# A relational graph layer on one core: the second part of the table stored in pieces of two units, and the last short column loaded by SyncE

**Profiler page.** One profiled execution on the slowest core, in us unless ns is written; L12 is line 12 of the kernel. 1 busy time (PEld: TensorE's weight loads), 2 busy tenths in 40 slices (PEclk: granted clock), 3 DMA queues, 4 the chain that ended last, 5 costly groups with the idle time before them and its releaser, 6 DMA issues.

```text
span 592.0 us, 11470 instructions
## 1 busy us (share of the span) xinstructions
PE 555.6 (94%) x2856; PEld 442.0 (75%) x2856; DVE 518.3 (88%) x1136; ACT 490.0 (83%) x833; POOL 403.4 (68%) x420
## 2 busy tenths in 40 slices
PE   7999999999998899999999999999999998999986
PEld 5767777777765678887878888777777777779954
DVE  4999998899940999999998899999999999999976
ACT  4877777666677998989897999998998999999874
POOL 1400477777777777777777777777777777777773
PEclk9999999999999899999999999999999999999999
DMA  9988789999999222222222222222222222222221
GB/s 238 322 327 356 283 273 351 376 330 343 341 374 336 59 53 53 56 54 54 55 55 55 56 51 56 56 53 56 72 53 72 56 56 70 55 68 57 55 73 48
DMA packets 40877, 85.96 MB, mean 145 GB/s; under 512 B 9787, under 2 KB 21289, under 8 KB 40806
## 3 DMA queue, kind: packets, MB, share of 16 engines
q1 hardware_dynamic: 24780, 56.83, 25.5%
q0 software_dynamic: 13120, 26.90, 18.6%
q10 hardware_dynamic: 2906, 1.45, 0.9%
HBM read 32.16 MB, written 52.98 MB: 144 GB/s over the span
## 4 chain that ended last, share of the span: by engine, by line
PE 40%; POOL 21%; issue 14%; ACT 12%; DMA 9%; DVE 3%; SPq 1%; ACTq 0%; POOLq 0%; DVEq 0%
PE psum L849 17%; PE psum L798 7%; POOL hT_lo L523 6%; PE psum L800 6%; PE psum L799 5%; DMA table<-stage 5%; POOL hT_hi L523 5%; POOL ring L523 5%; POOL w_lo L523 5%; ACT m_hi L663 5%; ACT w_hi L673 4%; ACT stage L638 3%; DVE m_lo L1208 2%; PE psum L856 1%; DMA x_sb<-in_x 1%
## 5 line engine op out<-in xcount | busy, mean ns | idle before, releaser
L1220 DVE TENSOR_SCALAR sel<-iota,src_abs 128x588 fp32r<-128x588 uint16 (+34 forms) x278 | 262.5, 944 | 0.6 <-issue 0.6
L523 POOL DMA_INDIRECT ring<-table,row_idx x162 | 155.5, 960 | 49.4 <-issue 47.3
L849 PE MATMUL psum<-sel,m_hi 128*128 128x512 f32 (+47 forms) x652 | 163.3, 344 | 22.6 <-DVE m_lo L1208 17.4
L638 ACT ACTIVATE stage<-psum,rstd 128x1024 f32<-128x1024 f32 x100 | 111.3, 1116 | 52.5 <-PE psum L800 42.8
L849 PEld LDWEIGHTS psum<-sel,m_hi 128*128 128x128 f32 x652 | 100.1, 189 | 71.2 <-DVE m_lo L1208 62.8
L849 PE MATMUL psum<-sel,m_lo 128*128 128x512 f32 (+47 forms) x652 | 149.7, 323 | 0.0
L673 ACT ACTIVATE w_hi<-iota,src_abs 128x588 fp32r<-128x588 uint16 (+30 forms) x138 | 121.9, 883 | 22.8 <-PE psum L849 21.8
L523 POOL DMA_INDIRECT ring<-table,ring_idx x104 | 100.2, 964 | 59.1 <-issue 30.8
L676 ACT ACTIVATE w_hi<-w_hi,one 128x588 fp32r<-128x588 f32 (+30 forms) x138 | 122.6, 888 | 4.5
L1208 DVE SCALAR_TENSOR_TENSOR m_lo<-ring,wgt,m_hi 128x128 fp32r<-128x128 f32 x266 | 85.7, 348 | 42.7 <-ACT m_hi L663 40.2
L849 PEld LDWEIGHTS psum<-sel,m_lo 128*128 128x128 f32 x652 | 105.1, 191 | 7.5
(11 more groups left out here) (131 smaller groups left out, 560.1 us busy)
## 6 DMA issues: line engine op xcount, KB each, us to landing
table<-stage SPq DMA_DIRECT2D x96, 512.0 KB, 4.6
w_lo<-table SPq DMA_DIRECT2D x768, 0.5 KB
ring<-table,row_idx POOLq DMA_INDIRECT x162, 3.4
ring<-in_L_gnn_weight_relation SPq DMA_DIRECT2D x4, 512.0 KB, 7.6
ring<-table,ring_idx POOLq DMA_INDIRECT x104
out<-x_sb ACTq DMA_DIRECT2D x5, 256.0 KB
x_sb<-in_x SPq DMA_DIRECT2D x2, 512.0 KB, 7.2
table<-stage SPq DMA_DIRECT2D x4, 256.0 KB, 3.9
```

Of the source, the lines that this page charges most:

```text
L523: nc.gpsimd.indirect_dma_start(out=row_of(c), out_offset=None, in_=from_rows, in_offset=bass.IndirectOffsetOnAxis(ap=indices[:, c:c + 1], ...
L638: nc.scalar.activation(stage[:, u % STAGE, 0:n * FEAT], prod_of(u), ACT.Copy, scale=rstd[:, g:g + 1]).then_inc(prod_copied, 1)
L849: last = nc.tensor.matmul(acc[:, a:e], part[:, c % MRING, :], chosen[:, a - lo:e - lo], start=False, stop=False, skip_group_check=True)
L1220: return nc.vector.tensor_scalar(sel[:, slot, 0:hi - lo].rearrange("p (t c) -> p t c", c=third), some, src_abs[:, c:c + 1], None, ALU.is_e ...
```

**Starting point.**

| what | value |
|---|---|
| median of 3 runs | 592.64 us |
| the profiled execution | 593.8 us, span 592.0 us |
| PE, DVE, ACT, POOL busy | 94%, 88%, 83%, 68% |
| L523, all indirect gathers | 410, 0.94 us each |
| from 130 to 180 us | 30 units stored, DMA share 0.99, 359 GB/s |
| last gather of POOL | starts at 582.6 us, 0.95 us |
| ACT waiting for a gather (L663), 540 us to the end | 7.4 us in 6 waits |
| the 73 stores from 60.5 us on, issue to landing | median 4.9 us |

**Computes.**

```python
# x (3125,128); src, dst, edge_type (53125,); edge_weight (53125,);
# weight_relation (32,128,128); root (128,128)
h   = maximum(layernorm(x), 0)
tab = einsum('nd,rdo->rno', h, weight_relation)      # 32 x 3125 rows of 128
msg = tab[edge_type, dst] * edge_weight[:, None]
out = x + segment_sum(msg, src, 3125) + h @ root
```

**Patch.** Units 0 to 15 are stored as before. From unit 16 on a store is issued only behind every second unit and takes both (1 MB, two neighbouring places of `stage`, 8 KB in each of 128 rows). Two new semaphores, one for each pair of places, count those stores, and the copy of unit u waits, from unit 20 on, for the pair store that held its place. Column 415, of which only 5 edges are real, is no longer gathered by GpSimd: SyncE loads its 5 rows, and it is added right behind column 411 instead of last. The last 6 columns, not 4, are added in the other orientation, and VectorE writes the selection matrices of some of them ahead of time.

```diff
+TWO_FROM, TWO = 16, 2
-TURNED_COLS, LAST_GROUPS = 4, 3
+TURNED_COLS, LAST_GROUPS = 6, 3
+LAST_ADD_LAG = 3
...
+END_COL, LAST_POOL_COL = COLS - 1, COLS - 2
+END_EDGES, END_FROM = EDGES - END_COL * P, 2 * PART
+END_POS = LATE_COLS[-1] + 1
+COL_AT = list(range(END_POS)) + [END_COL] + list(range(END_POS, END_COL))
...
+    early_sel = [c for c in range(turned_from + 1, COLS) if c in dve_cols]
+    early_sel_at = [turned_from - 2 + k for k in range(len(early_sel))]
...
+        def table_stored(eng, count):
+            for s in range(STAGE):
+                eng.wait_ge(stored[s], 16 * len(range(s, TWO_FROM, STAGE)))
+            for s in range(STAGE // TWO):
+                eng.wait_ge(two_stored[s], 16 * len(range(TWO_FROM + TWO * s, count, STAGE)))
...
                 sp.wait_ge(prod_copied, u + 1)
                 used = P if g < FULL_GROUPS else STORE_TAIL
-                sp.dma_start(table_nodes[g * P:g * P + used, t0 * FEAT:(t0 + n) * FEAT],
-                             stage[0:used, u % STAGE, 0:n * FEAT]).then_inc(stored[u % STAGE], 16)
+                if u < TWO_FROM:
+                    sp.dma_start(table_nodes[g * P:g * P + used, t0 * FEAT:(t0 + n) * FEAT],
+                                 stage[0:used, u % STAGE, 0:n * FEAT]).then_inc(stored[u % STAGE], 16)
+                elif u % TWO == TWO - 1:
+                    t1 = units[u - 1][0]
+                    sp.dma_start(table_nodes[g * P:g * P + used, t1 * FEAT:(t0 + n) * FEAT],
+                                 stage[0:used, u % STAGE - 1:u % STAGE + 1, :].rearrange("p s c -> p (s c)")
+                                 ).then_inc(two_stored[u // TWO % (STAGE // TWO)], 16)
...
+                    if r >= P * SP_COLS:
+                        p = END_FROM + r - P * SP_COLS
+                        sp.dma_start(late_rows[p:p + 1, SP_COLS, :],
+                                     table_rows[bass.ds(row, 1), :]).then_inc(end_rows_in, 16)
+                        continue
...
-                for c in range(b * BATCH, (b + 1) * BATCH):
+                for c in range(b * BATCH, min((b + 1) * BATCH, END_COL)):
...
-                if u >= STAGE:
+                if STAGE <= u < TWO_FROM + STAGE:
                     act.wait_ge(stored[u % STAGE], 16 * (u // STAGE))
+                elif u >= TWO_FROM + STAGE:
+                    act.wait_ge(two_stored[u // TWO % (STAGE // TWO)], 16 * ((u - TWO_FROM) // STAGE))
...
-                    if c in dve_cols:
+                    if c in dve_cols and c not in early_sel:
...
+                    if c in early_sel_at:
+                        k = early_sel_at.index(c)
+                        dve.wait_ge(col_summed, last_wide + 1)
+                        select_column(COL_AT[early_sel[k]], k, *window[early_sel[k]],
+                                      EARLY_SEL_AT).then_inc(turned_sel_ready, 1)
```

More of the change, by code:

```diff
@@ L125 @@
 LOADS = 16
+END_COL, LAST_POOL_COL = COLS - 1, COLS - 2
+END_EDGES, END_FROM = EDGES - END_COL * P, 2 * PART
+assert 0 < END_EDGES <= PART and IN_ROWS * SLOTS - EDGES == P - END_EDGES and IN_ROWS % 2 == 0
+END_POS = LATE_COLS[-1] + 1
+COL_AT = list(range(END_POS)) + [END_COL] + list(range(END_POS, END_COL))
 assert all(b % WAVES for b in LATE_BATCHES)
@@ L172, in build @@
     first_rows = table_rows[0:FIRST_ROWS, :]
-    late_idx = nc.dram_tensor("late_idx", (SP_COLS // BATCH, P, BATCH), U32, kind="Internal").ap()
-    window = windows()
+    late_idx = nc.dram_tensor("late_idx", (SP_COLS * P + END_EDGES,), U32, kind="Internal").ap()
+    by_column = windows()
+    window = [by_column[c] for c in COL_AT]
     turned_from = COLS - TURNED_COLS
@@ L214, in build @@
     dve_cols = [c for c in range(COLS) if c not in act_cols]
+    early_sel = [c for c in range(turned_from + 1, COLS) if c in dve_cols]
+    early_sel_at = [turned_from - 2 + k for k in range(len(early_sel))]
+    EARLY_SEL_AT = WIDE - LAST_GROUPS * P
+    last_wide = max(c for c, (lo, hi) in enumerate(window) if hi - lo > EARLY_SEL_AT)
+    assert len(early_sel) <= SRING and last_wide < turned_from - MRING
     from contextlib import ExitStack
@@ L264, in build @@
         act_sel = w_hi[:, 0:2 * WIDE].rearrange("p (s c) -> p s c", c=WIDE)
-        sp_idx = key[0:1, :, :].rearrange("p a c -> p (a c)")[:, 0:SP_COLS * P].bitcast(U32)
+        sp_idx = key[0:1, :, :].rearrange("p a c -> p (a c)")[:, 0:SP_COLS * P + END_EDGES].bitcast(U32)
         one = sb("one", [P, 1])
@@ L275, in build @@
         ring = sb("ring", [P, EARLY_SLOTS * FEAT])
-        H_BODIES, W_BODIES = GROUPS // BODY, RELS // BODY - -(-SP_COLS // BODY)
+        H_BODIES, W_BODIES = GROUPS // BODY, RELS // BODY - -(-(SP_COLS + 1) // BODY)
         ring_parts = [(ring[:, :], EARLY_SLOTS // BODY)]
@@ L335, in late_of @@
         def late_of(c):
-            return LATE_COLS.index(c) if c in LATE_COLS else None
+            return SP_COLS if c == END_COL else LATE_COLS.index(c) if c in LATE_COLS else None
         def fewer(c):
@@ L344, in missing @@
         def missing(c):
-            return fewer(c) + 16 * (c == COLS - BATCH)
+            return fewer(c) + 16 * BATCH * (c // BATCH == END_COL // BATCH)
         def prod_of(u):
@@ L391, in build @@
         stored = [sem(f"stored{s}") for s in range(STAGE)]
+        two_stored = [sem(f"two_stored{s}") for s in range(STAGE // TWO)]
         late_ready = sem("late_ready")
@@ L414, in build @@
         late_rows_in = [sem(f"late_rows_in{k}") for k in range(SP_COLS // BATCH)]
+        end_rows_in = sem("end_rows_in")
+        turned_sel_ready = sem("turned_sel_ready")
         out_stored = sem("out_stored")
@@ L475, in _ @@
                     for k, b in enumerate(LATE_BATCHES):
-                        sp.dma_start(late_idx[k], row_idx[:, b * BATCH:(b + 1) * BATCH]).then_inc(late_idx_out, 16)
+                        sp.dma_start(late_idx[k * P * BATCH:(k + 1) * P * BATCH].rearrange("(p s) -> p s", s=BATCH),
+                                     row_idx[:, b * BATCH:(b + 1) * BATCH]).then_inc(late_idx_out, 16)
+                    sp.dma_start(late_idx[SP_COLS * P:SP_COLS * P + END_EDGES].rearrange("(p s) -> p s", s=1),
+                                 row_idx[END_FROM:END_FROM + END_EDGES, END_COL:COLS]).then_inc(late_idx_out, 16)
@@ L477, in _ @@
                 if u == ROWS_BACK_AT:
-                    sp.wait_ge(late_idx_out, 16 * len(LATE_BATCHES))
-                    sp.dma_start(sp_idx, late_idx.rearrange("k p s -> (k p s)").rearrange("(o c) -> o c", o=1)).then_inc(late_idx_in, 16)
+                    sp.wait_ge(late_idx_out, 16 * (len(LATE_BATCHES) + 1))
+                    sp.dma_start(sp_idx, late_idx.rearrange("(o c) -> o c", o=1)).then_inc(late_idx_in, 16)
                 sp.wait_ge(prod_copied, u + 1)
                 used = P if g < FULL_GROUPS else STORE_TAIL
-                sp.dma_start(table_nodes[g * P:g * P + used, t0 * FEAT:(t0 + n) * FEAT],
-                             stage[0:used, u % STAGE, 0:n * FEAT]).then_inc(stored[u % STAGE], 16)
@@ L485, in _ @@
-            for s in range(STAGE):
-                sp.wait_ge(stored[s], 16 * len(range(s, UNITS, STAGE)))
+                if u < TWO_FROM:
[6 more added lines that the diff above has]
+                                 ).then_inc(two_stored[u // TWO % (STAGE // TWO)], 16)
@@ L487, in _ @@
+            table_stored(sp, UNITS)
             sp.wait_ge(late_idx_in, 16)
-            for r0 in range(0, P * SP_COLS, LOADS):
+            for r0 in range(0, P * SP_COLS + END_EDGES, LOADS):
                 _, found = nc.values_load_multi_w_load_instructions(
-                    sp_idx[0:1, r0:r0 + LOADS], [mybir.EngineType.SP], min_val=0, max_val=STORE_NODES * RELS - 1,
+                    sp_idx[0:1, r0:min(r0 + LOADS, P * SP_COLS + END_EDGES)], [mybir.EngineType.SP], min_val=0, max_val=STORE_NODES * RELS - 1,
@@ L515, in _ @@
             is_late = pool.value_load(late_i[0:1, 0:1], min_val=0, max_val=2 * COLS)
-            def table_stored(units):
-                for s in range(STAGE):
-                    pool.wait_ge(stored[s], 16 * len(range(s, units, STAGE)))
             def gather(b, from_rows, indices):
-                for c in range(b * BATCH, (b + 1) * BATCH):
+                for c in range(b * BATCH, min((b + 1) * BATCH, END_COL)):
                     nc.gpsimd.indirect_dma_start(
@@ L525, in gather @@
                         in_offset=bass.IndirectOffsetOnAxis(ap=indices[:, c:c + 1], axis=0),
-                    ).then_inc(last_in if c == COLS - 1 else gathered[b % WAVES], 16)
+                    ).then_inc(last_in if c == LAST_POOL_COL else gathered[b % WAVES], 16)
             def wave_landed(b):
@@ L540, in first_columns @@
             def first_columns(units_stored, from_rows):
-                table_stored(units_stored)
+                table_stored(pool, units_stored)
                 pool.wait_ge(w_lo_ready, len(STEPS))
@@ L553, in _ @@
             pool.wait_ge(decode, 1)
-            table_stored(UNITS)
```

(59 more changed lines are left out.)

**Effect.** Change in run time: +2.5%.

The changed kernel takes 609.67 us, the median of 4 runs (602.84 to 611.80), beside 592.34 us before: a ratio of 1.0252, with a 95% interval of 1.0214 to 1.0290. The profiled execution took 611.8 us, and its span is 609.9 us.

What follows compares the result with a forecast made beforehand. GpSimd's gather chain, released by a table store, was taken to set the end: 2.5 us later start plus about 4 us of stall less 1.3 us for the spared gather, 5 us more. It predicted 598 us, range 591 to 605 us.

Steps and rivals of the forecast that it cites:

- the end of the kernel: After the last gather: no cost in the sum; the adding engines' 7.4 us of waits near the end absorb their later start.
- The loop of the pairs: Table stores: two copies 2.3 us, landing about 5 us; 7.4 us for four units, 1.85 us each, against 1.80 us before.
- the shortest landing: A 1 MB store alone: 2.7 us for 512 KB plus 1.5 us for the other half, 4.2 us.
- 8 to 10 us later: End of the table stores: expected 8 to 10 us later than in the kernel before.
- The start of the gathers: GpSimd's first gather, released by unit 27's store: that store's landing expected 2.5 us later.
- The stall at the end of the table: GpSimd waiting for the last table store: about 4 us of new stall.
- 4 us of room: Between the last store's landing near 193 us and GpSimd's need at 197.4 us; lateness beyond it moves GpSimd too.
- The gather taken out: GpSimd's gather chain: one gather fewer, at 1.256 us a column, gains 1.3 us.
- The early selection matrices: Last columns: writing them ahead saves little, as the last column waits for its rows.
- The sum: Whole kernel: 2.5 us at the start, about 4 us of new stall, less 1.3 us: 5 us more.

**Why the prediction was wrong.**

The direction and the main cause were right: it said that a pair of places, held for two copies and one long landing, is too slow a ring, and that the table's stores would end late. It said 598 us with a range up to 605 us, and the kernel took 609.67 us. Two terms of its sum failed: the time in which a pair of places comes round, 7.4 us for four units where 8.0 us were measured, and the end of the kernel, put at next to nothing where it grew by 5.0 us.

The main cause of the loss is that from unit 16 on two pairs of places take the part of four single ones. With single stores put back into the changed kernel it took 593.65 us, with a ratio of 1.0011 to before; with the pair stores alone put into the kernel before it took 603.87 us, a ratio of 1.0188; with each pair stored as two pieces of 512 KB, but held and freed as a pair, 610.01 us; and with a third pair of places, 1 MB stores and all, 594.41 us. So it is the places, and not the size of the piece.

**The loop of the pairs.** The prediction took 1 MB to land in about 5 us and a pair of places to come round in 7.4 us, 1.85 us for a unit. The landing was right: with pairs alone the median from 130 to 180 us is 4.6 us, and the shortest landing, put at 4.2 us, is 3.9 us. The loop was not: from 60.9 to 205.2 us the changed kernel stored a unit each 2.00 us, 8.0 us for four, and with pairs alone a unit each 1.98 us. The semaphore records in the changed kernel's trace split the 8.0 us, as the mean of 35 loops: 0.58 us from a landing to the first copy, 2.23 us of two copies, 0.44 us between them, 0.09 us to the issue and 4.64 us to the landing. The sum had only copies and landing; it put the 1.1 us of the rest at nothing, as if the next unit were ready whenever a pair comes free. But ScalarE's wait passes on to TensorE, which can be only two units ahead in its four banks of PSUM: TensorE waited 12.3 us for copies instead of 4.0 us, and behind such a wait ScalarE waits for TensorE. The same sum for single stores, a copy of 1.12 us and a landing of 4.9 us over four places, gives 1.5 us for a unit where 1.80 us were measured before the change; that difference was to be seen beforehand. The prediction's "8 to 10 us later" for the end of the stores does not come out of its own pace either: 1.85 against 1.80 us over 72 units is 3.6 us, and with 2.5 us at the start about 6 us. The copies ended 15.5 us later.

**TensorE's clock.** The prediction had no term for it. In the changed kernel the copy of unit 28 started only at 63.96 us, when the pair store issued at 57.88 us had landed at 63.89 us; TensorE stood still for 2.22 us, and from 66 to 73 us its granted clock was 0.52. From 140 to 144 us it was 0.63, behind a wait of 2.06 us. The Trainium skill, page "TensorE: Matmul & The Clock Gate", Part 1, says that the gate is set by how busy the array has been recently; the trace agrees, since each fall stands behind a gap of TensorE. The clock is not the main cause of the slow stores: with pairs alone it was 1.00 from 130 to 180 us, the DMA share was 0.85 there as against 0.84, and over the whole table the stores went at nearly the same pace. What the spell around 65 to 73 us costs, which the kernel with pairs alone has too, was not separated. Among the four runs of the changed kernel the shortest, 602.84 us, has a mean clock of 0.990 and the two longest, 610.62 and 611.80 us, have 0.977; waits lower the clock and lengthen the time at once, so this does not say what the clock alone is worth.

**The start of the gathers.** The gathers may start once unit 27 is stored, and that was to be 2.5 us later. The first gather came 1.9 us later, so the size was about right. Its reason was not a slow ring alone: with three pairs of places, where the copies hardly wait for stores, the first gather was as late, 51.7 us behind the first copy. With single stores it was 49.7 and 50.3 us in two kernels, and with stores by twos 51.3 to 52.4 us in four. This part goes with storing two units together.

**The stall at the end of the table.** 4 us of new stall were forecast for GpSimd; its last wait for a table store was 6.1 us longer. The forecast was the stores' 8 to 10 us less 4 us of room. But gathers that start 2.5 us later reach the table's end later too, and those 2.5 us stood in the sum already; by its own numbers a stall of 1.5 to 3.5 us was left. It missed a second stall, 4.8 us more than before: the gathers into the last part of the ring wait until the weights are sorted. In the program TensorE turns the weights ahead of unit 53, and VectorE adds the root's products, which TensorE makes up to unit 83, between the steps of the sort; so the sort ends later when the units do.

**The gather taken out.** 1.3 us were to be gained, and GpSimd did have one gather less. (The prediction's 1.256 us a column divides by 105 starts, which have 104 steps between them; it is 1.27 us, and the 1.3 us stay.) With 1.9, 4.8 and 6.1 us lost and 1.3 us gained the last gather should start 11.5 us later; it started 12.9 us later.

**The end.** The early selection matrices were to save little. In fact the end grew by 5.0 us: from the last gather's start to the end of the span 14.4 us instead of 9.4 us. With single stores it is 13.8 us, and with pairs alone 9.6 us, so it comes from the other half of the change. That half lets six instead of four columns wait for the last bank to be copied out, 32 products instead of 20 in one unbroken chain behind a pause of TensorE. At the clock of 2.4 GHz they take 3.54 us, at 1.2 GHz 6.4 to 6.7 us, against 2.38 us before at 2.4 GHz. So 1.2 us are the products that were added, and about 3 us the lower clock. The prediction looked at the last column's rows and not at this chain. It stands against the gather that was spared, and by itself that half of the change brought a ratio of 1.0011 and no gain.

**The sum.** 1.9 + 4.8 + 6.1 - 1.3 for the gathers, 1.4 us of slower gathers and other rest, and 5.0 us at the end make 17.9 us, which is the difference of the two spans. The prediction had 2.5 + 4 - 1.3 = 5 us.

The Trainium skill, page "DMA: Bandwidth & Descriptors", section "Bandwidth", gives the rule to batch DMAs to 1 MiB or more; it was measured on loads issued by GpSimd. For the stores of this case the traces agree as far as the rate goes: with three pairs of places the DMA moved 378 GB/s from 130 to 180 us at a share of 0.97, instead of 359 GB/s at 0.99. With two pairs the 1 MB stores moved only 300 GB/s. What decided was how many such pieces the places could keep in flight.

**What to carry to other kernels.**

A larger store holds its buffer for the copies of all that it carries and then for its landing, so double the piece only together with the buffer; in the same bytes the producer works by fits and starts, and so does the engine that feeds it. When costing such a ring, look also at how far the next engine can run ahead (here two units), because two tight rings wait by turns, and try the sum first on the kernel as it is: where it gives 1.5 us and the trace 1.8 us, it lacks a term. And before work at the end of a kernel is gathered into one block, count what then stands in one chain behind a pause, at the halved clock too.

**What the runs showed of the hardware.**

Ahead of the gathers a 512 KB store landed in 2.6 us at the shortest and a 1 MB store in 3.9 us. Beside them the size of the piece hardly showed: from 130 to 180 us the medians were 4.6 us for 1 MB in two pairs of places, at a DMA share of 0.85, and 4.9 us for 512 KB in four single places, at 0.99. With three pairs of places the landings of those in `stage` took 5.8 us, at 0.97, and the copies still went faster than with single stores, 170.0 us against 172.5 us.

TensorE's clock fell to the lower level behind gaps of 2.1 to 2.2 us in its work on the changed kernel's table. At the very end it fell in one execution and not in another of nearly the same program: with single stores the last 32 products ran at 0.50 of the clock, with three pairs of places at 1.00. Both had a pause of 0.94 us for the last bank just ahead; shortly before it the first had two more pauses, of 0.62 and 0.63 us, and the second one of 0.43 us. That one thing is worth 2.8 us.
